# Row maxima in batches of four heads with a shorter lag, issued by ScalarE, and window blanks read from a row for each partition

**Profiler page.** How to read it: one execution, slowest core, us unless ns; L and a number is a source line. 1 busy time by engine, 2 the same in 40 slices (tenths; PEclk the granted TensorE clock), 3 DMA queues, 4 the chain that set the end, 5 groups by cost and what they waited for, 6 DMA issues and landing times.

```text
span 599.5 us, 16749 instructions
## 1 busy us (share of the span) xinstructions
PE 425.8 (71%) x6527; PEld 309.7 (52%) x6527; DVE 365.0 (61%) x1063; ACT 279.5 (47%) x645; POOL 186.0 (31%) x271
## 2 busy tenths in 40 slices
PE   3306237896876888886677888886667798967884
PEld 1103114575655565664455665665446566754663
DVE  5984048786554577785464576884465577755621
ACT  3302316664533665554453654654345466643451
POOL 6250002143202342443223151624132053232333
PEclk9999999998887899998988999998799799989998
DMA  7582646475763475576755474476743566533000
GB/s 183 124 176 49 191 150 206 144 219 150 160 171 115 132 203 164 155 211 134 164 124 156 128 229 135 135 220 153 162 140 101 168 176 195 172 106 107 18 12 14
DMA packets 111310, 87.71 MB, mean 146 GB/s; under 512 B 23359, under 2 KB 110977, under 8 KB 111233
## 3 DMA queue, kind: packets, MB, share of 16 engines
q1 hardware_dynamic: 111233, 86.66, 52.7%
HBM read 46.64 MB, written 39.92 MB: 144 GB/s over the span
## 4 chain that ended last, share of the span: by engine, by line
DMA 34%; PE 23%; DVE 14%; issue 11%; SPq 8%; ACT 8%; POOL 2%; DVEq 0%; ACTq 0%; POOLq 0%
DMA rel_space<-d_skew 22%; PE p_pv L1279 4%; DMA d_max<-maxT 4%; DMA q_st<-d_max 3%; PE p_s L1230 3%; DVE f_e L1084 3%; DMA d_skew<-d_rows 3%; ACT pT L736 3%; PE p_t L1259 3%; DVE rel_space L969 3%; PE p_m L1156 2%; PE p_m L1342 2%; SPq L417 2%; PE p_rv L1301 2%; PE p_t L1256 2%
## 5 line engine op out<-in xcount | busy, mean ns | idle before, releaser
L969 DVE CUSTOM_DVE_ANT_1 rel_space<-p_s,rel_space 128x512 f32<-128x512 f32 x246 | 164.7, 677 | 185.6 <-PE p_s L1230 99.7
L736 ACT ACTIVATE pT<-p_t 128x512 f32<-128x512 f32 x256 | 149.4, 601 | 78.4 <-PE p_t L1261 78.0
L1230 PE MATMUL p_s<-k_st,q_st 96*128 96x128 bf16 (+2 forms) x448 | 108.1, 313 | 44.5 <-DVE maxima L969 27.8
L1256 PE MATMUL p_t<-q_st,k_st 99*128 99x128 bf16 x512 | 75.0, 230 | 53.4 <-DMA q_st<-d_max 49.1
L1259 PE MATMUL p_t<-ident,rel_space 128*128 128x128 f32 x512 | 106.2, 291 | 0.0
L1256 PEld LDWEIGHTS p_t<-q_st,k_st 99*128 99x128 bf16 x512 | 46.2, 103 | 82.7 <-DMA q_st<-d_max 51.7
L1230 PEld LDWEIGHTS p_s<-k_st,q_st 96*128 96x128 bf16 x448 | 45.1, 106 | 74.8 <-DVE maxima L969 39.4
L1261 PE MATMUL p_t<-q_st,shift 99*128 99x256 bf16 x256 | 74.6, 291 | 0.0
L1279 PE MATMUL p_pv<-pT,vv 128*9 128x128 f32 x2048 | 68.8, 276 | 0.0
L621 POOL TENSOR_TENSOR f_g<-f_g,f_e 128x352 f32<-128x352 f32 x16 | 15.0, 940 | 169.3 <-DVE f_e L1084 169.3
L756 ACT ACTIVATE d_rows<-p_r 128x512 f32<-128x512 f32 x64 | 38.3, 599 | 61.5 <-PE p_r L1217 46.6
(11 more groups left out here) (163 smaller groups left out, 729.0 us busy)
## 6 DMA issues: line engine op xcount, KB each, us to landing
d_skew<-d_rows SPq DMA_DIRECT2D x64, 512.0 KB, 7.2
rel_space<-d_skew SPq DMA_DIRECT2D x32, 512.0 KB, 4.2
rel_space<-d_skew SPq DMA_DIRECT2D x32, 384.0 KB, 5.9
rel_space<-d_skew SPq DMA_DIRECT2D x32, 128.0 KB, 10.6
d_parts<-qk_parts SPq DMA_DIRECT2D x12, 224.0 KB, 4.2
k_st<-d_parts SPq DMA_DIRECT2D x8, 336.0 KB
k_st<-d_parts SPq DMA_DIRECT2D x8, 224.0 KB
d_parts<-qk_parts SPq DMA_DIRECT2D x12, 128.0 KB, 2.4
```

What stands on the lines that cost most here:

```text
L736: act.activation(pT[:, n % PRING, :, :].rearrange("p a b -> p (a b)"), p_t[n % 2][:, :], ACT.Exp)\
L969: dve.tensor_tensor_reduce(two_blocks(JUNK_AT + n % 2 * WIN), p_s[n % 2][:, :].rearrange("p (a c) -> p a c", c=WIN), two_blocks(ZERO_AT), ...
L1230: last = pe.matmul(p_s[n % 2][:, i * P:end * P], stack(n), k_st[0:SHIFT, b % 2, h // 2, source[i]:source[i] + (end - i) * P], start=True, ...
L1256: pe.matmul(p_t[n % 2][:, i * P:(i + 1) * P], k_st[:, b % 2, h // 2, source[i]:source[i] + P], query_stack(n), start=True, stop=True)
```

**Timings so far.**

| what | value |
|---|---|
| time, median of 3 | 602.94 us |
| the profiled execution: time, span | 601.26 us, 599.5 us |
| TensorE busy, granted clock over the span | 425.8 us (71%), 0.938 |
| VectorE, ScalarE, GpSimd busy | 365.0, 279.5, 186.0 us |
| share of the chain that ended last: all DMA, rel_space<-d_skew alone | 34%, 22% |
| TensorE's queue of weights (PEld L1256), waits for q_st<-d_max | 51.7 us in 14 waits |
| issue on SyncE of one write and one load of maxima (L461, L469), median | 292 ns, 256 ns |

**Computes.**

```
B, S, H, NH, DK, MRP = 4, 512, 128, 16, 8, 64
xn = layernorm(x)
# attention with relative positions, float32
idx = clip(k - q, -64, 64) + 64
logits = einsum('bhqd,bhkd->bhqk', q, k) + einsum('bhqd,qkd->bhqk', q, embK[idx])
w = softmax(logits)
s = (einsum('bhqk,bhkd->bhqd', w, v) + einsum('bhqk,qkd->bhqd', w, embV[idx])) @ Wo.T + bo
# feed-forward, activations and weights rounded to FP4 in blocks of 16
g = silu(fp4_linear(silu(fp4_linear(xn, w_gate)) * fp4_linear(xn, w_up), w_down))
out = x + s * g
```

**Modification.** The maxima go in batches of `HB` = 4 heads and not 8, so 64 batches and not 32. The lags between scores and what follows shrink by 4 slots. The write and the load of the maxima are issued by ScalarE in slots HB + 3 and HB + 5 after the batch's first, and no longer by SyncE. The blank columns come from `d_blank`, a tensor of 128 rows, one for each partition, filled with zeros at the start; before, all partitions and heads read the same zeros in `d_skew`.

```
-HB = 8
+HB = 4
-LAG_ST, LAG_EXP, LAG_PV = 16, 17, 22
+LAG_ST, LAG_EXP, LAG_PV = 12, 13, 18
-RELV_SLOTS = (34,) * 6 + (38,) * 6 + (42,) * 4
+RELV_SLOTS = (30,) * 6 + (34,) * 6 + (38,) * 4
+def batch_due(n, offset):
+    m, o = divmod(n - offset, HB)
+    return m if o == 0 and 0 <= m < HEADS // HB else None
+        d_blank = nc.dram_tensor("d_blank", (P, GRP, MRP), F32).ap()
 # SyncE
+            sp.dma_start(d_blank.rearrange("p g c -> p (g c)"), zeros).then_inc(s_z, 16)
-                    sp.wait_ge(s_z, 16 * SRING)
+                    sp.wait_ge(s_z, 16 * (SRING + 1))
-                    blank = bass.AP(d_skew.tensor, d_skew.offset + WIN, [[0, P], [0, GRP], [1, hi - lo]])
-                    sp.dma_start(win[:, g % BRING, :, lo:hi], blank).then_inc(s_br[g % BRING], 16)
+                    sp.dma_start(win[:, g % BRING, :, lo:hi], d_blank).then_inc(s_br[g % BRING], 16)
-                if at == 3 and 1 <= m <= HEADS // HB:
-                    write_maxima(m - 1)
-                if at == 5 and 1 <= m <= HEADS // HB:
-                    load_maxima(m - 1)
 # ScalarE: write_maxima and load_maxima as before, with act in place of sp
-                v = due(n, 36)
+                v = due(n, 32)
-                m, at = divmod(n, HB)
-                if at == 1 and 1 <= m <= HEADS // HB:
-                    maxima_first(m - 1)
-                if at == 2 and 1 <= m <= HEADS // HB:
-                    maxima_second(m - 1)
+                m = batch_due(n, HB + 1)
+                if m is not None:
+                    maxima_first(m)
+                m = batch_due(n, HB + 2)
+                if m is not None:
+                    maxima_second(m)
+                m = batch_due(n, HB + 3)
+                if m is not None:
+                    write_maxima(m)
+                m = batch_due(n, HB + 5)
+                if m is not None:
+                    load_maxima(m)
 # VectorE: maxima_rest(m, i) at batch_due(n, HB + 2 + i)
 # TensorE: turn_maxima(m) at batch_due(n, HB + 1), and in it
-                pe.wait_ge(a_r, min(AHEAD + 2 * m + 3, GROUPS))
+                pe.wait_ge(a_r, min(AHEAD + (m + 1) * HB // GRP + 1, GROUPS))
+                if m:
+                    pe.wait_ge(v_max, 2 * m)
```

More of the change, by code:

```diff
@@ L748, in maxima_second, with write_maxima, load_maxima @@
                 act.activation(maxT[:, 1, :], p_r[0:HB, P:2 * P], ACT.Copy).then_inc(a_max, 1)
+            def write_maxima(m):
+                act.wait_ge(a_max, 2 * (m + 1))
+                act.wait_ge(v_max, 2 * (m + 1))
+                if m >= 2:
+                    act.wait_ge(s_ml, 16 * (m - 1))
+                act.dma_start(d_max[m % 2], maxT[:, :, :]).then_inc(s_mw, 16)
+            def load_maxima(m):
+                u, half = divmod(m, NH // HB)
+                act.wait_ge(s_mw, 16 * (m + 1))
+                if u >= 2 * QRING:
+                    act.wait_ge(t_st, NH * (u - 2 * QRING + 1))
+                dst = q_st[SHIFT:SHIFT + 3, u // 2 % QRING, half * HB:(half + 1) * HB, u % 2 * P:(u % 2 + 1) * P]
+                act.dma_start(dst, d_max[m % 2].rearrange("h a q -> a h q")).then_inc(s_ml, 16)
             def copy_rel(g):
@@ L1043, in _ @@
                     partial_rows(n)
-                m, at = divmod(n, HB)
-                if at in (2, 3) and 1 <= m <= HEADS // HB:
-                    maxima_rest(m - 1, at - 2)
+                for i in range(2):
+                    m = batch_due(n, HB + 2 + i)
+                    if m is not None:
+                        maxima_rest(m, i)
                 u = due(n, 2)
@@ L1317, in _ @@
                     rel_scores(REL_IN[n])
-                m, at = divmod(n, HB)
-                if at == 1 and 1 <= m <= HEADS // HB:
-                    turn_maxima(m - 1)
+                m = batch_due(n, HB + 1)
+                if m is not None:
+                    turn_maxima(m)
                 if LAG_ST <= n < HEADS + LAG_ST:
```

**Forecast.** The prediction took slow blank-part transfers at edge windows to hold the order of work: 602.9 - 64 - 3 + 10 + 7 = 553 us, raised to 557 for waits remaining at the edges; range 538 to 582.

**Effect.** New time over old: 0.9506, so faster.

The kernel after takes 574.18 us, the median of 4 runs (571.29 to 576.78); in the same runs the kernel before takes 603.86 us. The ratio is 0.9506, with a 95% interval of 0.9452 to 0.956: 30 us less.

A forecast was written before the change was run, and what follows sets the result against it.

The forecast's parts named there:

- one gain of 64 us: TensorE over 80:600: all of it at the pace of 470:510 would need 456 us, not 520, 64 us less.
- the 4 us forecast for the landing: Blank part of an edge window: read from a row per partition, it lands in some 4 us, not 10.6.
- TensorE's work at 400.06 us: Stretch 80:600: TensorE's busy time, 400.06 us, divided by the better pace 0.877 to give 456 us.
- The maxima leave SyncE's queue: Maxima transfers: no longer delayed by late windows in SyncE's ordered queue; one of three parts sharing the 64 us.
- its way to a slower kernel: ScalarE blocked on 64 write landings holds up exponentials and TensorE, with blank reads still slow: 620 us; slower overall 0.06.
- Its price of 0.5 us for each of 64 batches: ScalarE blocked on each write's landing: about 0.5 us per write beyond the gain, in the slower case.
- all extra work together at 10 us: 32 more batches: added transposes, copies, subtractions, and ScalarE's issuing and possible waits for landing cost 10 us.
- The 620 us: Time of the whole kernel if blank reads stay slow and ScalarE blocks on 64 writes; slower overall 0.06.
- The shorter lag frees window buffers sooner: Window buffers come free four slots sooner, so loads can start earlier; one of three parts sharing the 64 us.
- 3 us of gain from the shorter filling: Filling of the kernel: four slots less give perhaps 3 us more gain.
- 7 us for the next batch's projections: Edge stretches: they also carry the next batch's projections, which stay, so 7 us of the gain are not had.
- the 4 us for waits that remain there: Edge stretches: some wait surely remains, raising the sum from 553 to 557 us.

**Why the prediction was right in its sum and wrong in its parts.**

The forecast was 557 us, between 538 and 582; measured were 574.18 us. Direction and range held, and the range held in part by luck. Two errors stood against each other: the gain was set too low, and two parts that were to bring time cost time.

**The main cause of the gain is the blank read; no other part of the change was seen to bring time.** The prediction let three parts share one gain of 64 us. With only the blank rows added to the kernel before it took 518.6 us, 89 us less; with the shared piece of zeros put back into the whole change, 661.8 us, 88 us more. The 128 KB landed in 10.6 us from one piece of 256 bytes and in 4.3 us from a row for each partition, so the 4 us forecast for the landing were about right (in the whole change it is 5.7 us).

The size was too small because the prediction kept TensorE's work at 400.06 us and changed only its pace. It took the pace from one stretch with 35.07 of 40 us busy, 0.877. With the rows alone the mean pace from 80 us on is lower than that, 374.30 of 437 us or 0.857, although its ten stretches of 40 us from 80 to 480 us, with 33.56 to 36.61 us busy, leave no slow part. But the same matmuls (6439 records before, 6424 here) were busy for 25.8 us less, at a granted clock of 0.97 instead of 0.93. That is what the forecast lacked. How much of it is the clock, and how much the modelled ends of matmuls, was not separated.

**"The maxima leave SyncE's queue" was counted as a gain and is the largest loss.** The step went wrong in its reading of TensorE's 49.1 us of waits for the maxima: it blamed SyncE's queue as such. The blank rows alone, with SyncE still issuing, brought that wait to 0.3 us. With the issues moved to ScalarE on top the kernel took 555.3 us, 37 us more; and the whole change with the issues given back to SyncE took 534.6 us, 40 us less than the measured 574.2. ScalarE stands at waits that SyncE can afford: for VectorE ahead of the write, and for the landing ahead of the load. And SyncE, held no longer, sends windows and keys beside the small transfers, which land later: in one batch a load of 6 KB took some 7 us while SyncE sent five large transfers. With the write on ScalarE and the load on SyncE the kernel took 532.4 us: 23 of the 37 us hang on the load, 14 on the write. How the load's 23 us divide between ScalarE's standing and the later landing was not separated.

The prediction named one half of this, ScalarE blocked on the landing, as its way to a slower kernel. Its price of 0.5 us for each of 64 batches is 32 us, near what was measured, but the sum put all extra work together at 10 us. The 620 us named for that case do not follow from its terms: 32 us on top of 602.9 with no gain at all would be 635.

**"The shorter lag frees window buffers sooner" brought no gain that the runs show.** With the old lag put back into the whole change, the kernel took 560.9 us: the lag of 12 slots costs 13 us with ScalarE issuing. The forecast had 3 us of gain from the shorter filling, and the earlier windows inside its 64. VectorE waited for no window with the blank rows alone and the lag of 16, so there was nothing for it to gain. What the shorter lag takes is slack between the maxima and their use: TensorE's wait for them is 7.7 us with 12 slots and not among the waits with 16. Those 7.7 us are not all of the 13; the rest is not attributed.

**The batches of four** cost 5.6 us at the old lag with ScalarE issuing, near the edge of what the runs can tell, though 57 us of idle time stand ahead of their transposes. Batches of four and the lag of 12 together cost 16 us with SyncE issuing (518.6 to 534.6). So the 10 us forecast for batches and issue were in truth some 6 for the batches and 37 to 40 for the issue.

**What the edges keep**, 7 us for the next batch's projections, and the 4 us for waits that remain there, were never isolated.

In sum, from the kernel before at 607 us: 89 less for the blank rows, 37 more for ScalarE issuing, 6 for batches of four, 13 for the lag, which is the 574 of the change. Of these 56 us of losses the prediction had 10. Against them it had 67 us of gain less 11 for the edges, 56 in all, where 89 were there. The parts were added in one order, and another order could divide the losses differently.

**What to carry to other kernels.**

When transfers on one in-order queue are late, find the slow one before moving the others: here waits of 49 us for small transfers vanished when a large neighbour was mended, and moving the small ones then cost 37 us. An engine that computes on the path is a poor issuer of a transfer whose data or landing it has to wait for; SyncE stood at the same waits in a kernel 37 us faster, and while it stood it sent no further large transfers beside the small one. And when a gain is worked out from a better pace, ask whether the busy time itself will stay: here it was held at 400 us and fell to 374 once the stops were gone.

**What the runs showed of the hardware.**

- A load of 128 KB in pieces of 256 bytes from one place in DRAM lands in 10.6 us (median of 32; 10.5 in the second kernel that reads so), the same load from 128 rows of 1 KB in 3.8 to 5.7 us in six kernels. What makes it slow was not separated: the shared address, the form of the access, or its place in `d_skew`, into which windows are written meanwhile. It also goes with slower neighbours: the 384 KB sent just before it landed in 5.9 us beside it and in 3.7 with the blank rows alone.
- A small write of 6 KB can land within 1.3 us with one window sent behind it on the same queue (issued at 306.56 us, and its load, which waits for the landing, at 307.83, in the kernel with the blank rows alone; the median from write to load there is 1.4 us, the longest 5.9). Beside four or five large transfers of SyncE, a write of 3 KB and a load of 6 KB needed 5.2 and some 7 us, though on a queue of their own.
- From 80 us on TensorE was busy for 400.06 us at a granted clock of 0.93 before, 374.30 us at 0.97 with the blank rows alone, 395.35 us at 0.96 after, and 376.30 us at 0.99 with SyncE issuing, the last two with 32 matmuls more. Kernels with fewer stops had the shorter work between them; which share the clock has in that is open.
